# A gated attention and feed-forward kernel: tile preparation, buffers of rounded h, and the order of the last steps rearranged

### What does this kernel compute?

```python
def mlstm(q, k, v):                      # k = v = ctx
    D = exp(log_D - max_log_D)           # decays from the gates, lower triangle
    C = (qh @ kh.T / sqrt(dh)) * D
    h = (C / (maximum(abs(C.sum(-1)), exp(-max_log_D)) + EPS)) @ vh
    return headwise_layernorm(h) * ln_scale

def weight_quant(w):                     # ternary weights
    scale = 1 / clip(mean(abs(w)), EPS); return clip(round(w * scale), -1, 1) / scale
def activation_quant(x):                 # 8 bits per row
    scale = 127 / clip(max(abs(x), -1), EPS); return clip(round(x * scale), -128, 127) / scale
def bitlinear(x, w): return activation_quant(rmsnorm(x)) @ weight_quant(w).T

x = x + mlstm(layernorm(x), ctx, ctx)
y = layernorm(x)
x = x + bitlinear(silu(bitlinear(y, w1)) * bitlinear(y, w2), w3)
```

### What was edited?

Tiles 0 to 3 are prepared earlier. VectorE does the head norm of the first half in steps 4 and 5 of the head loop, the largest values and factors of tiles 0 and 1 and the statistics of tiles 2 and 3 in step 6. GpSimd now rounds tiles 0 to 3 to 8 bits; VectorE's `quantise_x` is gone. The factors take two operations on VectorE and not four; the inverse roots of groups 0 and 1 come from ScalarE. ScalarE multiplies and rounds the third weight, GpSimd lays half of the second. LAG goes from 3 to 4, and `hq` and `hqT` have four buffers and not two. `sum_w3` goes from step 2 to step 4 of the feed-forward loop. At the end GpSimd makes the last output scales ahead of its pending residuals, the last two outputs have rows of their own, and the last tile is transposed and evacuated in two halves in two banks. The dummy products of `keep_warm` are dealt out anew. The diff, cut to its core:

```diff
-LAG = 3
+LAG = 4
+HBUF = 4
...
-        hq = sb("hq", [P, 2, FF], F16)
-        hqT = sb("hqT", [P, 2, FF], F16)
+        hq = sb("hq", [P, HBUF, FF], F16)
+        hqT = sb("hqT", [P, HBUF, FF], F16)
...
+        olast = D[:, 0:2, 0:E]
...
+            def lay_second_weights():
+
+                pool.wait_ge(s["wclip_ready"], 2)
+                g.tensor_scalar(w2q[:, 1, :], w2f[:, FF:], -ROUND32, 1.0, ALU.add, ALU.mult).then_inc(s["w2_laid"], 1)
...
-            def inverse_root(n):
-
-                ht = tile_groups[n]
-                pool.wait_ge(s["z_ready"], n + 1)
-                g.tensor_tensor(ts[:, 2, ht], ts[:, 1, ht], nhalf[:, 0:ht.stop - ht.start], ALU.pow
-                                ).then_inc(s["ra_ready"], 1)
+            def inverse_root_of_last():
+
+                ht = tile_groups[2]
+                pool.wait_ge(s["z_ready"], 3)
+                link(g.tensor_tensor(ts[:, 2, ht], ts[:, 1, ht], nhalf[:, 0:HALF], ALU.pow))
+                link(g.tensor_tensor(ts[:, 0, ht], ts[:, 1, ht], ts[:, 2, ht], ALU.mult))
+                g.tensor_scalar(ts[:, 3, ht], ts[:, 0, ht], Q_EPS / QMAX, 0.0, ALU.mult, ALU.add
+                                ).then_inc(s["pow_ready"], 1)
...
+                link(g.tensor_tensor(ts[:, 5, ht], ts[:, 4, ht], ts[:, 2, ht], ALU.mult))
...
+            all_pieces = range(0, JE * FF, PIECE)
             round_weights(0)
-            clip_weights(0)
+            clip_weights(0, all_pieces)
+            pool.wait_ge(s["ld_ln"], 32)
+            scale_heads(0, 0)
+            scale_heads(0, 1)
             round_weights(1)
-            clip_weights(1)
-            pool.wait_ge(s["ld_ln"], 32)
-            scale_heads(0)
-            residual(0)
-            round_weights(2)
-            clip_weights(2)
+            scale_heads(0, 2)
+            residual(0, 0)
+            residual(0, 1)
+            clip_weights(1, all_pieces[:3])
+            quantise_x(range(0, 2))
             scales_of_x(0)
-            scale_heads(1)
-            inverse_root(1)
-            residual(1)
+            clip_weights(1, all_pieces[3:])
+            lay_second_weights()
+            for b in range(VBANKS):
+                scale_heads(1, b)
+            quantise_x(range(2, HALF))
+            residual(1, 0)
+            residual(1, 1)
+            scales_of_x(1)
...
                 if i == 2:
                     quantise_x(range(HALF + 2, TILES))
                     scales_of_x(2)
-                if i % 2 == 0 and 2 <= i <= TILES:
-                    output_scales(i // 2 - 1)
                 if i < TILES - 2:
                     quantise_h(i)
+                if i % 2 == 0 and 2 <= i < TILES:
+                    output_scales(i // 2 - 1)
+                if i == TILES - 1:
+                    output_scales(TILES // 2 - 1)
                 if i == 0:
-                    scales_of_x(1)
-                    inverse_root(2)
+                    clip_weights(2, all_pieces[:2])
+                    inverse_root_of_last()
+                    clip_weights(2, all_pieces[2:])
...
-            def inverse_root_of_first():
-                ht = tile_groups[0]
-                act.wait_ge(s["z_ready"], 1)
+            def inverse_root(n):
+
+                ht = tile_groups[n]
+                act.wait_ge(s["z_ready"], n + 1)
                 a.activation(ts[:, 0, ht], ts[:, 1, ht], ACT.Ln).then_inc(s["lz_ready"], 1)
-                act.wait_ge(s["lz_ready"], 1)
-                a.activation(ts[:, 2, ht], ts[:, 0, ht], ACT.Exp, scale=-0.5).then_inc(s["ra_a"], 1)
+                act.wait_ge(s["lz_ready"], n + 1)
+                a.activation(ts[:, 2, ht], ts[:, 0, ht], ACT.Exp, scale=-0.5)
+                a.activation(ts[:, 3, ht], ts[:, 0, ht], ACT.Exp, scale=0.5, bias=floor_bias[:, 0:1]
+                             ).then_inc(s["ra_ready"], 1)
...
+            def round_third_weights():
+
+                act.wait_ge(s["wscale_ready"], 3)
+                act.wait_ge(s["wabs3_ready"], 2)
+                for half in range(2):
+                    c = slice(half * FF, (half + 1) * FF)
+                    last = a.activation(w3f[:, c], w3f[:, c], ACT.Copy, scale=wscale[:, 2:3], bias=ROUND32)
+                last.then_inc(s["wround_ready"], 1)
...
                     evacuate_heads(0, 2)
                     square_heads(0, 1)
                     square_normaliser(0, 0)
-                    lay_weights(0, 0)
-                if k == 4:
                     square_normaliser(0, 1)
                     inverse_head_deviation(0)
+                if k == 4:
+                    lay_weights(0, 0)
                     lay_weights(0, 1)
                 if k == 5:
-                    lay_weights(1, 0)
-                    lay_weights(1, 1)
-            centre_x(0)
-            inverse_root_of_first()
-            evacuate_heads(1, 0)
-            evacuate_heads(1, 1)
-            square_heads(1, 0)
-            quantise_x(range(1, 2))
+                    evacuate_heads(1, 0)
+                    centre_x(0)
+                    inverse_root(0)
+                if k == 6:
+                    evacuate_heads(1, 1)
+                    square_heads(1, 0)
+            inverse_root(1)
+            centre_x(1)
+            lay_weights(1, 0)
             evacuate_heads(1, 2)
             square_heads(1, 1)
             square_normaliser(1, 0)
@@ -687,7 +722,6 @@
             act.wait_ge(s["eab_ready"], 2)
             act.wait_ge(s["l1p_ready"], 2)
             a.activation(eab[:, 0, 0:1], eab[:, 1, 0:1], ACT.Silu).then_inc(s["act_chain"], 1)
-            centre_x(1)
 
             def gate_silu(i):
 
...
             gate_silu(0)
+            round_third_weights()
+            evacuate_xT()
             for i in range(TILES + LAG):
-                if i == 1:
-                    evacuate_xT()
                 if i + 1 < TILES:
                     gate_silu(i + 1)
                 if i == 1:
                     centre_x(2)
                 if i == 2:
                     quantise_x(range(HALF, HALF + 2))
-                if i == 2:
+                if i == LAG:
                     act.wait_ge(s["w3sum_laid"], 1)
                     a.activation(w3sum[:, :], bank[6][0:GROUP, 0:E], ACT.Copy).then_inc(s["w3sum_ready"], 1)
-                if i == TILES:
-                    evacuate_hT(i - TLAG)
                 if i == TILES - 1:
                     quantise_h(i - 1)
                 if i < TILES:
                     square_h(i)
-                if i == 0:
+                if i == TILES:
+                    evacuate_hT(TILES - 2)
+                if i == 2:
                     lay_weights(2, 0)
                     lay_weights(2, 1)
...
+                if n < 2:
+                    dve.wait_ge(s["ra_ready"], n + 1)
                 else:
-                    dve.wait_ge(s["ra_a"], 1)
-                link(v.tensor_tensor(clipx[:, ht], absx[:, ht], ts[:, 2, ht], ALU.mult))
-                link(v.tensor_scalar(ts[:, 4, ht], clipx[:, ht], Q_EPS, None, ALU.max))
-                link(v.reciprocal(invx[:, ht], ts[:, 4, ht]))
-                v.scalar_tensor_tensor(out=ts[:, 6, ht], in0=invx[:, ht], scalar=QMAX, in1=ts[:, 2, ht],
-                                       op0=ALU.mult, op1=ALU.mult).then_inc(s["qx_ready"], 1)
+                    dve.wait_ge(s["pow_ready"], 1)
+                link(v.scalar_tensor_tensor(out=ts[:, 4, ht], in0=absx[:, ht], scalar=1.0 / QMAX, in1=ts[:, 3, ht],
+                                            op0=ALU.mult, op1=ALU.max))
+                v.reciprocal(ts[:, 6, ht], ts[:, 4, ht]).then_inc(s["qx_ready"], 1)
...
                 if k == 3:
                     bound_floors()
                     normaliser(0, 0)
-                if k == 4:
                     normaliser(0, 1)
                     head_variance(0)
+                if k == 4:
                     inverse_scale(0)
+                    head_norm(0, 0)
                 if k == 5:
-                    head_norm(0)
+                    head_norm(0, 1)
                     weight_mean(2)
+                    statistics(0)
                 if k == 6:
-                    statistics(0)
-            largest_x(0)
-            factors_x(0)
-            quantise_x(range(0, 1))
+                    largest_x(0)
+                    factors_x(0)
+                    statistics(1)
             normaliser(1, 0)
+            largest_x(1)
             evacuate_first_xT()
             normaliser(1, 1)
+            factors_x(1)
             head_variance(1)
-            statistics(1)
             inverse_scale(1)
-            head_norm(1)
+            head_norm(1, 0)
+            head_norm(1, 1)
 
...
+            def evacuate_last_hT(half):
+
+                c = slice(half * FF // 2, (half + 1) * FF // 2)
+                dve.wait_ge(s["hT_half"], half + 1)
+                dve.wait_ge(s["down_done"], TILES - HBUF)
```

(142 more changed lines are left out.)

37 lines of the change are left out of this document (13 added, 24 removed).

### What did one profiled run look like?

One profiled execution on the slowest core, in us unless ns is written; L12 is line 12 of the kernel. 1 busy time (PEld: TensorE's weight loads), 2 busy tenths in 40 slices (PEclk: granted clock), 3 DMA queues, 4 the chain that ended last, 5 costly groups with the idle time before them and its releaser, 6 DMA issues.

```text
span 95.3 us, 3074 instructions
## 1 busy us (share of the span) xinstructions
PE 81.2 (85%) x1215; PEld 48.0 (50%) x1215; DVE 75.0 (79%) x181; ACT 66.8 (70%) x126; POOL 67.0 (70%) x113
## 2 busy tenths in 40 slices
PE   4996997999999999999959798939509999997570
PEld 1343872832758658668655233314116555465350
DVE  1057889999578866777969998999898989999660
ACT  0311598795986987899588695976974888899700
POOL 7960006998999989896999969534458378785750
PEclk9999999999999999999995569999999999999999
DMA  3899995159951000000000000031050055457205
GB/s 24 278 350 344 412 402 201 43 60 380 355 165 28 0 3 7 3 7 7 0 7 0 0 0 0 0 76 34 0 107 6 7 110 103 110 125 170 86 12 165
DMA packets 12977, 9.97 MB, mean 105 GB/s; under 512 B 7820, under 2 KB 11660, under 8 KB 12964
## 3 DMA queue, kind: packets, MB, share of 16 engines
q1 hardware_dynamic: 12352, 9.37, 32.3%
q10 hardware_dynamic: 612, 0.42, 2.2%
HBM read 6.97 MB, written 1.25 MB: 86 GB/s over the span
## 4 chain that ended last, share of the span: by engine, by line
DVE 37%; POOL 27%; PE 15%; issue 7%; ACT 6%; DMA 5%; DVEq 0%; POOLq 0%
PE wide L1267 7%; POOL vbd L340 6%; DVE kbd L1036 5%; DMA xs<-x 5%; DVE fs L1007 5%; PE bank L1307 5%; DVE st L772 3%; POOL w1f L380 3%; POOL w2f L380 3%; POOL hw L401 3%; DVE q L783 3%; POOL w2f L389 3%; POOL w1f L389 3%; POOL vbd L349 2%; DVE st L898 2%
## 5 line engine op out<-in xcount | busy, mean ns | idle before, releaser
L1067 PE MATMUL bank<-warm 128*128 128x512 bf16 x63 | 16.8, 417 | 1.3 <-DVE warm L766 1.2
L967 DVE TENSOR_TENSOR C<-wide,D 128x512 f32<-128x512 f32 x16 | 10.3, 684 | 4.2 <-PE wide L1123 3.9
L698 ACT ACTIVATE sil<-wide,ts 128x1024 f32<-128x1024 f32 x8 | 8.9, 1110 | 4.0 <-PE wide L1267 2.4
L1067 PEld LDWEIGHTS bank<-warm 128*128 128x128 bf16 x63 | 6.5, 107 | 9.8 <-issue 3.5
L1036 DVE SCALAR_TENSOR_TENSOR kbd<-wide,ts,sil 128x1024 f32<-128x1024 f32 x8 | 10.3, 1283 | 0.9 <-ACT sil L698 0.3
L631 ACT ACTIVATE D<-wide 128x512 f32<-128x512 f32 x16 | 9.3, 592 | 2.4 <-PE wide L1144 2.1
L1267 PE MATMUL wide<-w1q,xqT 128*128 128x512 bf16 x32 | 9.1, 411 | 1.7 <-DVE xqT L932 0.7
L467 POOL TENSOR_SCALAR hq<-kbd,fs 128x1024 f16<-128x1024 f32 x6 | 6.7, 1119 | 5.4 <-DVE fs L1012 5.3
L1186 PE MATMUL bank<-vbd,C 128*64 128x34 f32 x256 | 9.7, 232 | 1.0 <-DVE C L967 1.0
L1007 DVE TENSOR_REDUCE fs<-kbd 128x1 f32<-128x1024 f32 x8 | 9.8, 1220 | 0.3
L1186 PEld LDWEIGHTS bank<-vbd,C 128*64 128x64 f32 x256 | 8.7, 145 | 2.4 <-DVE C L967 1.6
(11 more groups left out here) (144 smaller groups left out, 180.6 us busy)
## 6 DMA issues: line engine op xcount, KB each, us to landing
xs<-x SPq DMA_DIRECT2D x2, 512.0 KB, 6.4
kT<-ctxT SPq DMA_DIRECT2D x2, 512.0 KB, 7.5
vs<-vpair SPq DMA_DIRECT2D x2, 512.0 KB, 9.3
w1f<-w1T SPq DMA_DIRECT2D x1, 1024.0 KB, 11.9
w2f<-w2T SPq DMA_DIRECT2D x1, 1024.0 KB, 5.2
w3f<-w3T SPq DMA_DIRECT2D x1, 1024.0 KB, 7.7
out<-C SPq DMA_DIRECT2D x8, 128.0 KB, 1.8
gd<-gparts SPq DMA_DIRECT2D x2, 96.0 KB, 3.0
```

The lines of the kernel that those rows point to most:

```text
L698: a.activation(sil[:, i % 2, :], wide[0][:, :], ACT.Silu, scale=ts[:, 7, i:i + 1]).then_inc(s["sil_ready"], 1)
L967: v.tensor_tensor(C[:, c % 2, :], bank[2 + c % 2][:, :], D[:, c % 3, :], ALU.mult).then_inc(s["C_ready"], 1)
L1067: mm(bank[b][:, :], warm[:, 0:P], warm[:, :], start=True, stop=True)
```

### How long did it take before?

| | before |
|---|---|
| median of 2 runs | 98.84 us (98.49 to 99.18) |
| profiled execution | 97.09 us, span 95.3 us |
| PE (TensorE) busy | 81.2 us, 85% |
| DVE (VectorE) busy | 75.0 us, 79% |
| ACT (ScalarE) busy | 66.8 us, 70% |
| POOL (GpSimd) busy | 67.0 us, 70% |
| mean granted TensorE clock | 0.964 |
| chain of waits, largest shares | DVE 37%, POOL 27%, PE 15% |

### Did it help?

The kernel now needs 2.4% less time.

| | before | changed |
|---|---|---|
| median of all runs | 98.74 us (97.15 to 99.74, 10 runs) | 95.82 us (95.48 to 97.28, 11 runs) |
| profiled execution | 97.09 us, span 95.3 us | 95.79 us, span 93.9 us |
| PE busy | 81.2 us | 80.0 us |
| DVE busy | 75.0 us | 71.7 us |
| ACT busy | 66.8 us | 67.8 us |

The ratio of the compared runs is 0.9756, with a 95% interval of 0.9705 to 0.9807, so the changed kernel is faster, but a gain of over 2% is not certain. Disturbed runs are left out of it, which is why it lies nearer to 1 than the ratio of the medians, 95.82/98.74 = 0.970.

A forecast was written before the change was run, and what follows sets the result against it. The prediction took VectorE's program order to bound the kernel where the change acts. Gains of 2.9 us by tile 2, less 0.9 for the column sum, plus 0.3 at the end, made 2.3 us: 96.5 us, range 94.4 to 98.6.

The forecast's parts named there:

- a front that it made too small: From the first h products to tile 2: work removed from VectorE and ScalarE was to gain 2.9 us together.
- VectorE's program order between the first h products: h of tiles 0, 1 and 2 start at 57.95, 64.93 and 69.94 us because preparation of later tiles stands between them.
- 2.1 us as the price of the largest values, factors and rounding of tiles 2 and 3: Between h of tiles 0 and 1, VectorE work from 60.79 to 62.93 us goes into the head loop or to GpSimd.
- 0.5 us to h of tile 0: ScalarE's centring of tiles 2 and 3 (0.80 us) moves ahead of the first silu; only 0.5 us counted as gain.
- the head norm still comes late: Before the first silu, the table load and second half's head norm stay late, so centring's 0.80 us counts as 0.5.
- 0.3 us to the shorter factor chain up to tile 2: On VectorE, two factor operations less for tiles 4 to 7 give about 0.3 us.
- 0.9 us for the column sum of the third weight: In step 4 TensorE has little slack and the first down product waits for ScalarE's copy: 0.9 us lost.
- 0.3 us to the end: The last tile's halves bring little and the extra down product fits into the last rounding's wait: 0.3 us gained.
- The strongest way to the other side: In head-loop step 6 VectorE waits for centring; loop ends 2 to 3 us later, TensorE's clock falls, time about 101 us.

### Why was the prediction right, and which of its steps were not?

The main cause of the measured outcome is the earlier preparation of the tiles, which takes work out of VectorE's and ScalarE's programs around the first products h: h of tile 3 started at 68.83 us and not at 73.70, 4.87 us earlier. With the preparation of tiles 2 and 3 alone put back the kernel took 98.19 us and not 95.82. The changed kernel gives back 1.39 us of that by the last h, 1.17 of them at tile 5, and 2.08 us at the end, and keeps 1.4 us of the span between the two profiled executions (95.3 and 93.9 us; 98.74 and 95.82 us in the medians). The prediction said 96.5 us. Its direction and its cause were right; its total came near because a front that it made too small stood beside an end whose sign it had wrong.

- It named VectorE's program order between the first h products as the bound, and 2.1 us as the price of the largest values, factors and rounding of tiles 2 and 3. Right: the step from h of tile 0 to tile 1 went from 6.89 to 4.91 us, 1.98 less. With this preparation alone put back the step was 6.55 us, 1.64 more, and the kernel took 98.19 us, though TensorE kept its full clock from 50 to 58 us. Of those 2.37 us above 95.82, about 0.85 was a gate at 1.2 GHz later on.
- It gave 0.5 us to h of tile 0. It was 1.83 us (57.95 to 56.12). The term was mis-sized, by the reason "the head norm still comes late". Before, VectorE did factors and rounding of tile 0 after the head loop, ahead of the second half's normaliser, so that its head variance started at 53.83 us; in the changed kernel it starts at 52.80, 1.03 us earlier, and ScalarE's table load and first silu follow it. Counted from the last C, the first h came after 9.32 us before; after 9.03 with only the dummy products moved, so 0.29 us came with them and the full clock; after 8.16 with the whole change but the preparation of tiles 2 and 3 and their centring put back, so 0.87 us goes to the work that no longer stands ahead of the head variance; and after 7.36 with the centring ahead of the table load again, 0.80 us. The changed kernel had 7.47.
- It gave 0.3 us to the shorter factor chain up to tile 2. The step from tile 1 to 2 shrank by 0.72 us (5.10 to 4.38), so by tile 2 the lead was 4.5 us and not 2.9. With the preparation of tiles 2 and 3 and its centring put back, and TensorE at full clock for that gate, the step was 4.68 us: 0.42 of the 0.72 us do not depend on that preparation, and no run divides them further. It did not count that tile 3 would gain too, 0.34 us.
- It charged 0.9 us for the column sum of the third weight. The mechanism was right, TensorE's slack and the wait of the first down product; the lead lost 1.39 us from tile 3 to the last h. With the sum one step earlier the kernel took 94.69 us, 1.13 less, and the step from tile 4 to 5 was 2.97 us and not 4.14; some 0.4 us of the loss stayed, at the step from tile 3 to 4 (3.52 us against 3.13 before).
- It credited 0.3 us to the end. This step failed outright: the stretch from the last h to the end grew by 2.08 us. It looked at the last tile's halves and at TensorE, and not at what the new order on GpSimd made wait. The scales of the last two tiles need the last h and take 2.1 us on GpSimd; placed ahead of the residual of tile 3, whose input was ready at 85.08 us, they held it to 87.44 us. That residual holds ScalarE's output buffer, and the scaled output of tile 5 holds the last down product (0.92 us of idle TensorE) and, by the store of tile 3, the last residual. With the residual ahead of the scales the kernel took 94.32 us, 1.50 less, and the stretch was 10.30 us. In that kernel the last row was computed 7.13 us after the start of the last h, against 7.21 before, so what was credited brought 0.1 us; the other 0.7 us against 9.57 lie behind the last row, and their cause is open.
- The strongest way to the other side, a longer head loop and a falling clock, did not come: the last C started at 48.65 us against 48.63, and the clock from 50 to 58 us rose from 0.59 to 1.00. The prediction had not counted on that rise. That rise gave little by itself: the kernel before with only its dummy products moved had the clock of 1.00 there, h of tile 0 only 0.29 us earlier, and took 98.85 us. Its clock fell later on, however, from 73 to 76 us, so a kernel with the old order and the full clock throughout was not measured. What stays open is how much of the difference between the medians (2.9 us) and the profiled spans (1.4 us) is clock: runs of the kernel before with a mean clock of 0.947 took 98.4 us or more, those with 0.964 about 97 us, and those of the changed kernel had 0.984 to 1.000. Against those of 0.964 the gain is about 1.3 us, near that between the spans.

On the clock the profile and the Trainium skill agree. The page "TensorE: Matmul & The Clock Gate", in "Part 1: The HAM clock gate (the "warmup" mystery)", says that a gate sets the clock by how busy TensorE has been, with 1.2 GHz as the lower level; here four matmuls of 512 columns took 1.89 us at a granted clock of 0.50 and 1.04 us at 1.00.

### What carries over to other kernels?

When work is moved ahead of other work in an engine's program, look at when its input comes, how long it takes, and what becomes ready meanwhile: here scales that could start only with the last h, and took 2.1 us, went ahead of a residual whose input was ready before them, and through two buffers they held the last matrix product. Work that an in-order engine does between two tiles of a chain is worth nearly its full length when it goes (1.98 of 2.1 us here), until the next wait takes over, so add up the lead tile by tile and see where it shrinks again. A filler such as the column sum belongs in a hole of the new schedule, not at the step that its consumer's number suggests.

### What did the runs show of the hardware?

VectorE and GpSimd held each other up over the rounding of the last h on VectorE. Where GpSimd had just begun a 128x256 addition (88.64 us in the kernel before, 0.05 us ahead), the rounding took 1.22 us; where it began first, 0.75 us. Then GpSimd's scale of 128x2, else 0.19 us, took 0.67 us and ended with it (86.00 against 85.95 us). The timeline of all engines of the kernel before:

```profile
88.64 0.72 POOL L474 TENSOR_TENSOR C<-C,x 128x256 f32<-128x256 f32 x1 [1.45 <-ACT C L726]
88.69 1.22 DVE L1018 TENSOR_SCALAR hq<-kbd,fs 128x1024 f16<-128x1024 f32 x1
...
89.45 0.51 POOL L458 TENSOR_SCALAR fs<-fs 128x2 f32<-128x2 f32 x1
```

All eight profiles of this case fall in one of these two groups, 1.22 to 1.23 us or 0.75 us. By the page "SBUF — State Buffer" of the Trainium skill, section "SBUF: two separate sides", VectorE and GpSimd share a pair of ports under an exclusive lock: for a VectorE operation in a mode that uses two ports, or with two inputs in SBUF while GpSimd reads SBUF, whichever starts first holds the pair for its whole instruction. The traces agree that the order decides who is held up. They do not agree on the whole length: the 0.67 us that the addition still had to run and the 0.75 us of the rounding would make 1.42 us, and 1.22 was measured. No run here shows in which mode the rounding ran.

The clock's slow level also moved rather than went. With the dummy products alone changed it left 50 to 58 us and came back at 73 us, behind 3.12 us of idle TensorE; the kernel before has the same idle time there and no fall. Two kernels with the same work differed only in the place of a centring on ScalarE. The one with the centring ahead of the table load had the slow level under a gate at 61.5 us, the other under dummy products at 58 to 60 us; that other was 0.8 us later at the first h and made it up by the quicker gate (98.19 and 98.24 us).
